# A two-layer graph network: 3 of 416 tiles of gathered rows fetched by SyncE, one row at a time, instead of by GpSimd

### Which function is being tuned?

```python
# layer 0: spline weights (8 per edge, from edge_attr_3), gather, per-kernel matmul, segment sum
xj  = x[src]                                          # the gather of rows
z   = (B[:, :, None] * xj[:, None, :]).reshape(E, 8 * 64)
out = segment_sum(z @ W, dst) / max(count(dst), 1) + x @ root
x1  = layernorm(x + elu(batchnorm(out)))
# layer 1: gather and sum of node rows plus edge features
agg = segment_sum(x1[src] + edge_attr_64, dst)
h   = relu(agg @ W1 + b1) @ W2 + b2
y   = layernorm(x1 + batchnorm(h))
```

### Which lines change?

The last three tiles of chunk 43 (counted from 0) are no longer gathered by GpSimd; their 384 source indices are loaded into one partition of the free part of `u`. In the loop trips 1 to 8 (32 chunks) SyncE, behind each chunk's load of edge features, does twelve times: read one index into a register, and start one transfer of that row of `x` (256 bytes) to a list in DRAM. When slot 3 comes free for chunk 43, one transfer brings the 384 rows from the list into it. GpSimd's and TensorE's loops are split around the chunks 40 to 43, which stand unrolled; TensorE waits for 16 counts a tile fewer in that slot from there on, and once for the new transfer.

```diff
+    BY_ROW = 3
+    ROWS_OF_CHUNK = 12
+    ROW_TRIPS = BY_ROW * P // (ROWS_OF_CHUNK * SLOTS)
+    ROW_CHUNK = 10 * SLOTS + SLOTS - 1
...
+        fetch_list = u[0:1, NT * C + PN:NT * C + PN + BY_ROW * P].bitcast(I32)
+        fetched_dram = nc.dram_tensor("fetched_scratch", (BY_ROW * P, C), F32).ap()
...
-            with sp.Fori(0, NCH // SLOTS - 1) as i:
+            def fetch_row(n):
+                row = sp.value_load(bass.AP(u, offset=n + (NT * C + PN), ap=[[N, 1], [1, 1]]).bitcast(I32),
+                                    min_val=0, max_val=N - 1)
+                sp.dma_start(fetched_dram[bass.ds(n, 1), :], x[bass.ds(row, 1), :]).then_inc(row_fetched, 16)
+
+            for s in range(SLOTS):
+                load_ea(s, s)
+
+            sp.wait_ge(missed_ready, 1)
+            first = (ROW_CHUNK * CH + CH - BY_ROW) * P
+            sp.dma_start(fetch_list, src[first:first + BY_ROW * P].rearrange("(o e) -> o e", o=1)).then_inc(list_loaded, 16)
+            sp.wait_ge(list_loaded, 16)
+            with sp.Fori(1, 1 + ROW_TRIPS) as i:
+                for s in range(SLOTS):
+                    load_ea(i * SLOTS + s, s)
+                    for n in range(ROWS_OF_CHUNK):
+                        fetch_row((i - 1) * (SLOTS * ROWS_OF_CHUNK) + (s * ROWS_OF_CHUNK + n))
+            with sp.Fori(1 + ROW_TRIPS, ROW_CHUNK // SLOTS) as i:
+                for s in range(SLOTS):
+                    load_ea(i * SLOTS + s, s)
+            for c in range(ROW_CHUNK - SLOTS + 1, ROW_CHUNK + 1):
+                load_ea(c, c % SLOTS)
+                if c == ROW_CHUNK - SLOTS + 1:
+
+                    sp.wait_ge(row_fetched, BY_ROW * P * 16)
+                if c == ROW_CHUNK - 1:
+                    sp.wait_ge(z_done, ROW_CHUNK * 2 + 2)
+                    sp.dma_start(rows[:, SLOTS - 1, CH - BY_ROW:CH, 0:C], fetched_dram.rearrange(
+                        "(t p) c -> p t c", p=P)).then_inc(list_loaded, 16)
+            with sp.Fori(ROW_CHUNK // SLOTS + 1, NCH // SLOTS - 1) as i:
                 for s in range(SLOTS):
                     load_ea(i * SLOTS + s, s)
...
-            def gather_chunk(i, s, in_step):
+            def gather_chunk(i, s, in_step, tiles=CH):
                 c = i * SLOTS + s
...
-                for t in range(CH):
+                for t in range(tiles):
...
-            with nc.Fori(LEAD_TRIPS, NCH // SLOTS, engines=[pool.engine], head_slot={pool.engine: 0}) as i:
+            with nc.Fori(LEAD_TRIPS, ROW_CHUNK // SLOTS, engines=[pool.engine], head_slot={pool.engine: 0}) as i:
+                for s in range(SLOTS):
+                    gather_chunk(i, s, in_step=True)
+            for s in range(SLOTS):
+                gather_chunk(ROW_CHUNK // SLOTS, s, in_step=True, tiles=CH - BY_ROW if s == SLOTS - 1 else CH)
+            with nc.Fori(ROW_CHUNK // SLOTS + 1, NCH // SLOTS, engines=[pool.engine], head_slot={pool.engine: 0}) as i:
                 for s in range(SLOTS):
                     gather_chunk(i, s, in_step=True)
...
+            def wait_rows(i, s, half):
+                late = isinstance(i, int) and s == SLOTS - 1 and half == 1 and i >= ROW_CHUNK // SLOTS
+                pe.wait_ge(gathered[s][half], i * GATHERED + (GATHERED - (BY_ROW * 16 if late else 0)))
+                if late and i == ROW_CHUNK // SLOTS:
+                    pe.wait_ge(list_loaded, 32)
...
-            with pe.Fori(1, NCH // SLOTS - 2) as i:
+            with pe.Fori(1, ROW_CHUNK // SLOTS) as i:
                 for s in range(SLOTS):
                     chunk(i, s)
-            for c in range(NCH - 2 * SLOTS, NCH - 1):
+            for c in range(ROW_CHUNK // SLOTS * SLOTS, NCH - 1):
```

More of the change, by code:

```diff
@@ L220, in gnn_two_layers @@
         begun = sem("begun")
+        list_loaded, row_fetched = sem("list_loaded"), sem("row_fetched")
         gathered = [[sem(f"gathered{s}{half}") for half in "ab"] for s in range(SLOTS)]
@@ L423, in _ @@
                                     base=0, pattern=[[-1, P]], channel_multiplier=1).then_inc(ident_ready, 1)
-            def gather_chunk(i, s, in_step):
+            def gather_chunk(i, s, in_step, tiles=CH):
                 c = i * SLOTS + s
-                if isinstance(i, int) and s < STEP:
+                if isinstance(i, int) and i == 0 and s < STEP:
                     pool.wait_ge(idx_loaded if s == 0 else idx_ready, 16 if s == 0 else 1)
@@ L560, in chunk @@
                     if t % (CH // 2) == 0:
-                        pe.wait_ge(gathered[s][half], i * GATHERED + GATHERED)
+                        wait_rows(i, s, half)
                         pe.wait_ge(zsb_ready, c * 2 + (half + 1))
```

### What did one profiled run look like?

The page is one execution under the profiler, slowest core; times in us unless marked ns, Lnnn a source line. Parts: engine busy times, 40 slices in busy tenths (PEclk is TensorE's granted clock), DMA queues, the critical chain, the costliest instruction groups (busy, mean ns, idle before and its releaser), DMA issues.

```text
span 640.9 us, 14135 instructions
## 1 busy us (share of the span) xinstructions
PE 509.1 (79%) x3082; PEld 375.4 (59%) x3083; DVE 443.2 (69%) x1577; ACT 227.3 (35%) x492; POOL 399.4 (62%) x423
## 2 busy tenths in 40 slices
PE   5087878878888788879988978898778986589993
PEld 2065666666666566667766756676666765334542
DVE  6997676676676676676666666766677763789765
ACT  4033433433333333333324423333333341530144
POOL 6877777777777777777777777777777770000000
PEclk9996967787767787786568676776878775689997
DMA  5342222322222222222222212222222110000002
GB/s 119 66 101 59 60 57 45 59 59 59 43 59 43 59 58 46 56 59 51 50 43 59 59 42 59 59 43 59 55 47 57 29 27 5 0 1 1 1 1 50
DMA packets 77853, 30.57 MB, mean 48 GB/s; under 512 B 69797, under 2 KB 71170, under 8 KB 77826
## 3 DMA queue, kind: packets, MB, share of 16 engines
q1 hardware_dynamic: 63473, 16.59, 11.4%
q0 software_dynamic: 13312, 13.66, 11.0%
q10 hardware_dynamic: 1040, 0.00, 0.1%
HBM read 29.41 MB, written 0.80 MB: 47 GB/s over the span
## 4 chain that ended last, share of the span: by engine, by line
PE 29%; DVE 23%; issue 17%; DVEq 13%; POOL 10%; DMA 4%; ACT 3%; ACTq 1%; SPq 0%; POOLq 0%
POOL rows L437 10%; DVEq L1114 9%; PE ps L564 8%; PE ps L510 6%; DVE agg L1121 5%; DVE ohp L1109 5%; PE ps L731 5%; DVE pair L1106 4%; DMA rows<-in_x,idx 3%; PE ps L736 3%; PE ps L532 2%; DVE whot L1096 2%; DVEq L1121 1%; PE ps L762 1%; DVEq L1106 1%
## 5 line engine op out<-in xcount | busy, mean ns | idle before, releaser
L437 POOL DMA_INDIRECT rows<-in_x,idx x416 | 398.2, 957 | 129.0 <-issue 119.7
L564 PE MATMUL ps<-whot,rows 128*128 128x108 f32 x816 | 221.5, 363 | 69.8 <-DVE whot L1096 31.3
L564 PEld LDWEIGHTS ps<-whot,rows 128*128 128x128 f32 x816 | 184.6, 256 | 114.9 <-issue 48.4
L510 PE MATMUL ps<-pair,ohp 128*125 128x500 bf16 x416 | 204.2, 493 | 22.3 <-DVE ohp L1109 12.8
L846 ACT CAST adj<-ps 125x500 f32 x208 | 123.7, 595 | 235.2 <-PE ps L516 206.1
L1106 DVE TENSOR_SCALAR pair<-iota_h,comb 128x500 bf16<-128x500 int16 x416 | 129.0, 372 | 60.8 <-issue 40.4
L1121 DVE TENSOR_TENSOR agg<-agg,ps 128x24 f32 x416 | 74.8, 180 | 90.9 <-issue 40.4
L510 PEld LDWEIGHTS ps<-pair,ohp 128*125 128x125 bf16 x416 | 71.9, 174 | 35.2 <-issue 22.5
L1109 DVE TENSOR_SCALAR ohp<-iota_h,srcp 128x125 bf16<-128x125 int16 x416 | 77.8, 278 | 0.0
L532 PE MATMUL ps<-z_sb,wk 64*64 64x96 f32 (+1 forms) x848 | 59.9, 296 | 0.0
L1096 DVE TENSOR_TENSOR whot<-ps,basis 128x864 f32<-128x864 f32 x52 | 55.0, 1058 | 7.0
(11 more groups left out here) (198 smaller groups left out, 315.5 us busy)
## 6 DMA issues: line engine op xcount, KB each, us to landing
rows<-in_edge_attr SPq DMA_DIRECT2D x51, 256.0 KB
rows<-in_x,idx POOLq DMA_INDIRECT x416, 2.4
x_nm<-in_x SPq DMA_DIRECT2D x1, 781.2 KB
out<-u SPq DMA_DIRECT2D x3, 224.0 KB
adj<-in_edge_attr SPq DMA_DIRECT2D x1, 576.0 KB
rows<-in_edge_attr SPq DMA_DIRECT2D x1, 224.0 KB
adj<-in_src SPq DMA_DIRECT2D x1, 192.0 KB
adj<-in_dst SPq DMA_DIRECT2D x1, 192.0 KB
```

Of the source, the lines that this page charges most:

```text
L437: pool.indirect_dma_start(rows[:, s, t, 0:C], None, x, bass.IndirectOffsetOnAxis(ap=idx[:, s * CH + t:s * CH + t + 1], axis=0)).then_inc(g ...
L510: return nc.tensor.matmul(m_ps[0:PN, g % MB, 0:PAIRS], ohp[:, par, t, :], pair[:, par, t, :], start=(n == 0), stop=(n == GROUP - 1), skip_ ...
L564: last = nc.tensor.matmul(z_ps[:, half, at:at + ZW], rows[:, s, t, :], whot[:, par, t, :], start=True, stop=True)
```

### How fast was the old version?

| | |
|---|---|
| Time, 3 runs | median 643.1 us (641.71 to 644.33) |
| Profiled execution | 642.68 us, its span 640.9 us |
| Granted TensorE clock, mean | 0.792 |
| GpSimd (POOL) busy | 399.4 us (62%), 416 gathers, last start 528.1 us |
| TensorE (PE) busy | 509.1 us (79%) |
| VectorE (DVE) busy | 443.2 us (69%) |
| ScalarE (ACT) busy | 227.3 us (35%) |
| DMA | 30.57 MB, mean 48 GB/s |

### What was predicted before the run?

The prediction took GpSimd's stream of gathers to bound the chunks: 643.1 us, less 3.7 for three gathers, plus 0.3 for split loops, gives 639.7 us, 8 times in 10 between 637.5 and 644.0 us.

### Faster or slower?

The edit cost 44.8% of the run time.

| | before | changed |
|---|---|---|
| Time, median of 10 runs each | 642.53 us (640.45 to 644.33) | 929.68 us (926.37 to 933.89) |
| Ratio to before, 95% interval | | 1.448 (1.4445 to 1.4516) |
| Span of the profiled execution | 640.9 us | 928.4 us |
| Granted TensorE clock, mean | 0.792 | 0.695 |

The kernel became 287 us slower. The page of the changed kernel: first the span, then GpSimd in 40 slices, the packets of the instruction queue, the chain of waits by engine and by line, and the two groups with the largest change (busy us, mean ns, idle before them and what ended most of it).

What follows compares the result with a forecast made beforehand.

Steps and rivals of the forecast that it cites:

- GpSimd's stream of gathers is the bound: In the chunks GpSimd issues 416 gathers almost without a real wait; three fewer at 1.245 us each save 3.7 us.
- the other engines can follow: In the last eight chunks TensorE can come forward 3.7 us, as its waits for gathered rows are about 11 us there.
- The split loops: Loops split around the unrolled chunks may cost a few tenths of a us; 0.3 us was added in the sum.
- Twelve rows take SyncE some 5 to 9 us: Per chunk on SyncE, issues of 0.27 to 0.63 us plus register loads estimated at 0.1 to 0.2 us fit its pause.
- its pause of 8.8 us: SyncE's idle time per chunk before the change: 387.1 us in 44 waits.
- Edge features are asked for about three chunks ahead: SyncE's feature loads run about three chunks early, so a little lateness does no harm.
- The strongest way to the other side: A SyncE row costs 1.0 us, not under 0.8; 32 chunks each over 2 us late, TensorE waits, about 685 us.
- the weight of 0.12 for slower: Chance given to the whole kernel being slower by over 0.5%, beside 0.48 for faster and 0.40 for within 0.5%.

### Why was the prediction wrong?

I had forecast 639.7 us. The kernel took 929.68 us, 1.448 times the 642.53 us of before.

**The main cause: a row costs SyncE 1.475 us of its own time, and twelve of them no longer fit into a chunk.** The index load, the small register instructions and the transfer run one after the other on one engine. Twelve are 17.7 us, the feature load with its gaps is 0.9 us, and about 1.0 us a chunk goes into a pause at the loop's way back and into steps that are longer than usual: 19.6 us, where GpSimd's gathers need 10 us. For 32 chunks SyncE therefore set the pace; the stretch with the rows reached from 42.6 to 671.0 us, 628.4 us. With all of SyncE's work for the rows taken out, the first feature load behind the same 32 chunks started at 342.8 us, 328.2 us earlier, and the span was 291.1 us shorter; the 37 us between the two were absorbed by the chunks loaded ahead. Against the kernel before the loss is 287 us. In the profile it shows as 51% of the chain on SyncE and 329.3 us in which TensorE waited for edge features.

What shows it: with all of SyncE's work for the rows taken out, the kernel took 639.42 us. With the 384 index loads alone it took 637.65 us, with 384 transfers alone 640.88 us. The loads fit into the pauses (0.64 us each) and the transfers just about fill them (0.77 us each); both together are 1.475 us a row and do not fit. With four rows a chunk in full the kernel took 642.12 us, a ratio of 0.9973; with eight, 714.42 us at 12.7 us a chunk; with twelve, 929.68 us at 19.6 us a chunk. Up to GpSimd's 10 us nothing is lost. Above it SyncE falls further behind with every chunk; the first 35 us or so are absorbed, and from there on every row costs its 1.475 us.

Point by point:

- *GpSimd's stream of gathers is the bound, and three gathers fewer are worth 3.7 us that the other engines can follow.* Right. Without the rows on SyncE the ratio to before was 0.993 (0.9908 to 0.9952), 4.7 us with 3.7 us in the interval, and the last gather started at 525.2 instead of 528.1 us.
- *The split loops cost at most a few tenths of a us.* Nothing against it: the same kernel has them, though its interval, 3.1 to 5.9 us less than before, is too wide for a few tenths.
- *Twelve rows take SyncE some 5 to 9 us, just inside its pause of 8.8 us.* **This step failed.** That is 0.4 to 0.75 us a row, and a row took 1.475 us. The forecast's own terms (0.27 to 0.63 us for an issue and 0.1 to 0.2 us for a load) give 4.4 to 10.0 us, so already by them the upper end lay outside the pause. The transfer was priced about right (0.53 us measured). The index load was not: its 0.1 to 0.2 us came from no row, and its record is 0.27 us. Left out altogether were the six small register instructions of each row, 0.34 us, and the gaps behind each instruction, 0.3 us.
- *Edge features are asked for about three chunks ahead, so a little lateness does no harm.* Right. With 384 transfers alone the first feature load behind the 32 chunks started 29.1 us later than without any, and the kernel took 640.88 us.
- *The strongest way to the other side: a row at 1.0 us makes each chunk over 2 us late, and the time is about 685 us.* The mechanism was the one that came: SyncE late in each of 32 chunks, TensorE waiting for edge features once the chunks in hand are used up. The price of a row was too low, as the excess over 10 us was 9.6 us a chunk, and so was the weight of 0.12 for slower. The time put to it was too low as well: the kernel with eight rows a chunk spends 8 x 1.475 = 11.8 us on them, about what twelve at 1.0 us would take, and it took 714.42 us.

The trace of before had a price for the index load, on the engines that already do such loads for each tile (line, queue, operation, then ns minimum/median/maximum of the kernel before):

```profile
L1114 DVEq TENSOR_LOAD <-base x416: 298/301/557, 44.9 to 533.0; - x139
...
L515 PEldq TENSOR_LOAD <-turn x207: 293/301/493, 34.7 to 526.3; - x104
```

With 0.3 us for the load and 0.45 us for the transfer, the middle of what the forecast's rows gave, a row is 0.75 us before anything is counted between them, and twelve are 9.0 us: the pause is already used up. That alone would not have shown the loss, as a chunk of 10 us still cost nothing, but it left no room for the register instructions and the gaps.

The Trainium skill, in "DMA: Bandwidth & Descriptors", section "Latency and other measured facts", gives about 600 ns as the floor of a `tensor_load`. The record of the instruction is 0.27 us here, less than half of that, and for the instruction alone the measurement decides. From one load to the next, with the register instructions and gaps between them, it is 0.64 us, which is near that figure.

One part of the cost is settled less well. In the kernel with twelve rows SyncE stands still at the end of a loop trip of four chunks. The chain of waits between 196 and 203 us, and the packets of the instruction queue in the window 198.8 to 201.7 us and in the trip from 278 to 356 us:

```profile
198.81 0.06 SPq L390
198.87 2.73 issue
201.60 0.06 SPq L390
...
q14 instruction: 1, 0.01, 1.4%
...
q14 instruction: 5, 0.04, 0.4%
```

A trip takes 78.4 us there (202 to 280 us), of which 48 rows are 70.8 and four feature loads 3.6. Of the 4.0 us that are left most is the pause, which was 2.5 to 3.1 us in six of the eight trips; the rest lies in longer steps. The 4.0 us are 32 us in eight trips, a tenth of the loss. With eight rows a chunk nothing is left over: SyncE's longest idle piece at the way back is 0.21 us there. The packets of the instruction queue were 55 with twelve rows, 19 with eight and 16 before. With twelve rows five come in a trip, and one comes during the pause; with eight none came between 165 and 510 us. The kernels with 48 loads alone or 48 transfers alone in the loop body had 18 and 19. So it looks as if a loop body of 48 full rows has to be brought in anew in each trip and one of 32 does not. Pause and packets go together in time; no run isolated them. The Trainium skill, in "Runtime: NRT & Kernel Launch", section "Instruction fetch mechanics", calls the instruction memory a FIFO that is refilled in blocks of 16 KiB. The packets here are of 8 KB (0.45 MB in 55); whether the pause is such a refill, no run here shows.

### What carries over to other kernels?

Price work that is moved to an idle engine by everything that the engine executes for one item, load, register operations, transfer and the gap behind each of them, and hold the sum against the pause per turn, not against the total of idle time. The transfer is the visible part and was here only 0.53 of 1.475 us. Where the sum comes close to the pause, do fewer items a turn: as long as they fit they are free, and beyond that each costs its full price in every turn. Work that is issued ahead buys a single stretch of lateness, here some 35 us in all, and not one for every turn.

### What was not expected of the hardware?

- A transfer of 256 bytes from DRAM to DRAM occupies SyncE for 0.52 to 0.53 us, more than the load of a whole chunk of edge features (256 KB), 0.37 to 0.39 us.
- The sum of a row's two halves, measured apart, is 0.64 + 0.77 = 1.41 us, and both together are 1.475 us: nothing of the index load hides behind the transfer before it.
- A loop of SyncE with 48 rows in its body paused for 2.5 to 3.1 us on its way back, and the instruction queue moved 0.45 MB, five packets in a trip; with 32 rows there was no such pause, and it moved 0.16 MB.
